# Where the step of two stands in eight matmul passes of a chunk: in what TensorE reads, or in what it writes

## The chip, the cores and the metric

The kernel runs on one core of a Trainium2 chip. The metric is the device time of one execution in microseconds (us); the kernel before was timed in three runs, with a median of 1824.02 us (1823.7 to 1825.31). A profiled execution of it took 1823.94 us.

## The reference, cut to what matters

The input `x` is 16 images of 256 channels and 64 x 64 pixels, in fp32. A shared branch works on channels 0 to 127, a mixture of experts (2 of 4 per image) on channels 128 to 255; a last 1x1 product joins the two.

```python
h     = silu(dwconv3(x_s, sw_dw) * sbn1_s + sbn1_b)        # shared branch, 128 channels
out_s = silu(conv1x1(h, sw_pw) * sbn2_s + sbn2_b)
def expert(...):                                           # 4 experts, 256 hidden channels
    h = silu(conv1x1(x_d, we) * s1 + b1)
    h = silu(dwconv3(h, wd) * s2 + b2)                     # 3x3, one filter per channel
    return conv1x1(h, wp) * s3 + b3 + x_d
out_d = einsum('ebchw,be->bchw', eouts, gate)              # gate: top 2 of a softmax per image
out   = conv1x1(concat([out_s, out_d]), pw) * bn_s + bn_b + x
```

## The kernel before, in words

An image is cut into 4 chunks of 16 rows, so that there are 64 chunks of 1024 pixels (`PX`); every 1x1 product of a chunk is made in two halves of 512 pixels (`HALF`), and each fp32 matmul of the program is two records in the trace, two passes over its 512 columns.

The two chosen experts have 4 blocks of 128 hidden channels. The 3x3 convolution of blocks 0 and 1 is done by VectorE (`tap`, L755, into the PSUM tiles `acc`), that of block 2 by ScalarE and GpSimd (`product`, L612; `add`, L438). That of block 3 (`PE_BLOCK`), and that of the shared branch, is done on TensorE (`slot_conv`, L843): 32 small matmuls on tiles of 64 x 32, for a chunk and a branch. They work on pairs of rows and pairs of columns: a result comes off the convolution with its pixels ordered by row parity `o`, then column parity `q`, then pair of rows `m`, then pair of columns `x`. ScalarE drains it (L644 for block 3, L652 for the shared branch), and SyncE's DMAs bring it into `h2[:, 3]` and `h2s` in that same order, `(o q m x)`.

Two products read these tiles. `shared_pointwise` (L867, called spw here) reads `h2s` in two matmuls. `proj` (L895) sums the four blocks over two halves, row parity 1 and then 0; blocks 0 to 2 are read as rows of 64 pixels, and block 3 through `natural`, so that all four add up in the same order of pixels, `(m x q)`, in one run of 512 PSUM columns. That is 4 matmuls of a chunk which read through `natural`: two in spw, and the one of block 3 in each half of `proj`, 8 passes in the trace.

All matmuls share two PSUM tiles of 1024 columns, `mm[0]` and `mm[1]`, in turn (`plan_psum`): a group may begin when the group two before it has been drained. The order of every engine's work is written out by hand. TensorE's is `PE_ORDER`: expand 0, final 0, expand 3, shared convolution, final 1, expand 2, convolution of block 3, (router, once in 4 chunks), proj, expand 1, spw; each item has a lag in chunks. `ACT_ORDER`, `DVE_ORDER`, `POOL_ORDER` and `SP_ORDER` do the same for the others. The drains that matter here:

- expand 1 (L829) is drained by ScalarE (L585), spw by ScalarE (`shared_out`, L661, which writes `out_s`), proj by VectorE (`expert_sum`, L768, one instruction for a half, into `out_d`), the two finals (L907) by VectorE (`output`, L781).
- `final` needs `out_s` and `out_d`. After spw TensorE makes expand 0, which needs expand 1 drained, and then final 0, which needs `out_s`.

The views of the PSUM tile that the drains read have their pixels in the natural order in a half, and are not touched by the change.

Of the kernel before, what the change touches and what calls it, by code (L numbers as in the profile page):

```python
# [13 lines left out]
P = 128  # L14
# [5 lines left out]
HALF = PX // 2  # L20
# [19 lines left out]
PAIRS = ROWS // 2  # L40
IMG_PAIRS = H // 2
CPAIRS = W // 2
# [17 lines left out]
S_SPW = 0  # L60
# [66 lines left out]
def last_chunk(k):  # L127
    return k % CHUNKS == CHUNKS - 1
# [20 lines left out]
def moe_conv_kernel(nc, x, xs, experts, shared, out):  # L149
    with ExitStack() as ctx:  # L150
        def sb(name, shape, dt=F32):
            return ctx.enter_context(nc.sbuf_tensor(name, [P, *shape], dt))
# [14 lines left out]
        h2 = sb("h2", [BLOCKS, PX])  # L167
        h2s = sb("h2s", [PX])
# [4 lines left out]
        proj_w = sb("proj_w", [2, K, 256])  # L173
        stat = sb("stat", [S_LEN])
# [117 lines left out]
        def by_parity(t):  # L292

            return t.rearrange("p (m o x) -> p o m x", o=2, x=W)

        def natural(t, o):

            return t.rearrange("p (o q m x) -> p o m x q", o=2, q=2, m=PAIRS)[:, o]

        block = ctx.enter_context(nc.Block())  # L300

# [513 lines left out]
        def _(pe):  # L815
            def drained(group):

                name, *rest = plan[group][1]
                s, value = drain[name](*rest)
                return s, value  # L820
# [41 lines left out]
            def shared_pointwise(k):  # L862
                ps = mm[plan[("spw", k)][0]]
                pe.wait_ge(*drained(("spw", k)))
                pe.wait_ge(h2sn_in, 16 * PARTS * (k + 1))
                for o in range(2):
                    mmul = nc.tensor.matmul(ps[:, HALF * o:HALF * (o + 1)], stat[:, S_SPW:S_SPW + P], natural(h2s[:], o),  # L867
                                            start=True, stop=True)
                mmul.then_inc(pe_spw, 1)

            def proj(k):
                par = (k // CHUNKS) % 2
                ps = mm[plan[("proj", k)][0]]
                pe.wait_ge(*drained(("proj", k)))
                guests = [(name, k + ahead) for name, ahead in AHEAD.items() if last_chunk(k + ahead) and k + ahead < STEPS]
                for name, last in guests:
                    if name == "router":
                        router(last)
                    else:
                        logits(last)  # L880
                pe.wait_ge(pool_route, N_POOL * (k // CHUNKS + 1))
                for half in (1, 0):
                    if half == 0:
                        for guest_of in guests:
                            pe.wait_ge(*drain[guest_of[0]](guest_of[1]))
                    cols = slice(HALF * half, HALF * (half + 1))
                    for b in range(BLOCKS):
                        if b == PE_BLOCK:
                            pe.wait_ge(h2n_in, 16 * PARTS * (k + 1))
                        else:  # L890
                            pe.wait_ge(act_h2[b], k + 1)
                        src = by_parity(h2[:, b])[:, half]
                        if b == PE_BLOCK:
                            src = natural(h2[:, b], half)
                        mmul = nc.tensor.matmul(ps[:, cols], proj_w[:, par, b // 2, P * (b % 2):P * (b % 2 + 1)], src,  # L895
                                                start=(b == 0), stop=(b == BLOCKS - 1))
                    mmul.then_inc(pe_proj, 1)

# [12 lines left out]
            def router(k):  # L911
                if not guest("router", k) and plan[("router", k)][1]:
                    pe.wait_ge(*drained(("router", k)))
                pe.wait_ge(act_sum, k + 1)
                for c in range(CHUNKS):
                    mmul = nc.tensor.matmul(small("router", k)[0:R, 0:1], stat[:, S_RW1:S_RW1 + R], xsum[:, c:c + 1],  # L916
                                            start=(c == 0), stop=(c == CHUNKS - 1))
                mmul.then_inc(pe_router, 1)

            def logits(k):  # L920

                if not guest("logit", k) and plan[("logit", k)][1]:
                    pe.wait_ge(*drained(("logit", k)))
                pe.wait_ge(act_hid, k // CHUNKS + 1)
                nc.tensor.matmul(small("logit", k)[:, 0:E], hid[0:R + 1, :].broadcast_to([R + 1, P]),  # L925
                                 stat[0:R + 1, S_RW2:S_RW2 + E], start=True, stop=True).then_inc(pe_logit, 1)

            def step(k):
                for name, *arg, lag in PE_ORDER:
                    if not present(k + lag):  # L930
                        continue
                    if name == "proj":
                        proj(k + lag)
                    elif name == "expand":
                        expand(k + lag, *arg)
                    elif name == "final":
                        final(k + lag, *arg)
                    elif name == "conv":
                        conv(k + lag)
                    elif name == "sconv":  # L940
                        shared_conv(k + lag)
                    elif name == "spw":
                        shared_pointwise(k + lag)
                    elif name == "router" and last_chunk(k + lag) and not guest(name, k + lag):
                        router(k + lag)
                    elif name == "logit" and last_chunk(k + lag) and not guest(name, k + lag):
                        logits(k + lag)
# [3 lines left out]
            ps = mm[plan[("bias", 0)][0]]  # L951
            for m in range(2):
                mmul = nc.tensor.matmul(ps[:, E * m:E * (m + 1)], pw_s[:, 1, P * m:P * (m + 1)], stat[:, S_B3:S_B3 + E],
                                        start=True, stop=True)
# [114 lines left out]
```

## Time and profile before

| | |
|---|---|
| median of 3 runs | 1824.02 us |
| the profiled execution's own time | 1823.94 us |
| its span in the trace | 1822.1 us |
| TensorE matmuls busy | 1769.7 us (97%) |
| VectorE busy | 1592.0 us (87%) |
| ScalarE busy | 1569.0 us (86%) |
| GpSimd busy | 1291.7 us (71%) |
| DMA queue q1, share of 16 engines | 67.0% |
| TensorE's granted clock | 0.999 of full speed |

Busy time is the union of an engine's records. A matmul's record begins when its columns begin to stream and ends when the last result is out, so records of neighbours overlap: the time that a pass takes from the next is read from one start to the next, not from its length. PEld is the load of weights, which runs beside the matmul ahead of it, and its starts are listed one by one.

### The profile page before, as it was taken

The numbers are of one execution on the slowest core, as the hardware profiler recorded it, in microseconds if no ns is written. First come the engines' busy times: TensorE is split into PE (matmuls) and PEld (weight loads), VectorE is DVE, ScalarE is ACT, GpSimd is POOL, SyncE is SP. The second block draws the span as 40 slices with busy tenths as digits, with TensorE's granted clock in tenths as the row PEclk, the third lists the DMA queues.
The fourth block names the chain that finished last, engine by engine and source line by source line (L and its number), as shares of the span: only waits on it lengthen the run. The fifth ranks groups of instructions, "written<-read, shape, count | busy, mean of one in ns | idle before, by whom it ended". The sixth has DMA issues, their size and how long they took to land.

```text
span 1822.1 us, 33418 instructions
## 1 busy us (share of the span) xinstructions
PE 1769.7 (97%) x11684; PEld 783.1 (43%) x11684; DVE 1592.0 (87%) x1476; ACT 1569.0 (86%) x1890; POOL 1291.7 (71%) x948
## 2 busy tenths in 40 slices
PE   4799999999999999999999999999999999999997
PEld 1344444444444444444444444444444444444442
DVE  1889989899898989989989898988989899898895
ACT  4998898888888988988988988988988988888873
POOL 1877777777767767777777777777777777777672
PEclk9999999999999999999999999999999999999999
DMA  6756767667676766867667676766767667666552
GB/s 216 228 197 201 244 214 228 220 220 220 221 235 203 238 219 196 250 210 229 216 213 232 215 230 215 234 209 217 237 205 241 217 204 244 191 215 199 180 187 104
DMA packets 207671, 391.45 MB, mean 215 GB/s; under 512 B 23056, under 2 KB 154128, under 8 KB 199312
## 3 DMA queue, kind: packets, MB, share of 16 engines
q1 hardware_dynamic: 207504, 389.31, 67.0%
q8 instruction: 94, 1.54, 0.3%
q14 instruction: 73, 0.60, 0.1%
HBM read 185.80 MB, written 67.11 MB: 139 GB/s over the span
## 4 chain that ended last, share of the span: by engine, by line
PE 93%; DVE 3%; ACT 1%; issue 1%; DMA 1%; SPq 0%; POOL 0%; DVEq 0%; ACTq 0%; POOLq 0%
PE mm L895 26%; PE mm L907 24%; PE mm L829 24%; PE mm L843 13%; PE mm L867 7%; DVE acc L755 2%; DMA x_sum<-x 1%; ACT prod L612 0%; PE mm L925 0%; DMA sel<-experts 0%; PE mm L916 0%; DVE x_d L781 0%; ACT h L635 0%; ACT x_sum L554 0%; ACT h L585 0%
## 5 line engine op out<-in xcount | busy, mean ns | idle before, releaser
L438 POOL TENSOR_TENSOR part_sum<-part_sum,prod 128x1008 f32<-128x1008 f32 (+3 forms) x512 | 1189.0, 2322 | 461.2 <-ACT prod L612 435.9
L755 DVE SCALAR_TENSOR_TENSOR acc<-h,sel,acc 128x1008 f32<-128x1008 f32 (+3 forms) x1024 | 1249.7, 1259 | 16.1 <-ACT h L585 7.0
L612 ACT ACTIVATE prod<-h,sel 128x1008 f32<-128x1008 f32 (+3 forms) x512 | 569.1, 1126 | 0.0
L829 PE MATMUL mm<-x_d,sel 128*128 128x512 f32 x1024 | 484.7, 597 | 19.5 <-DMA sel<-experts 10.3
L895 PE MATMUL mm<-h,proj_w 128*128 128x512 f32 x1024 | 484.6, 626 | 4.0 <-ACT h L635 2.9
L585 ACT ACTIVATE h<-mm,sel 128x1024 f32<-128x1024 f32 x192 | 231.0, 1203 | 109.1 <-PE mm L829 109.0
L829 PEld LDWEIGHTS mm<-x_d,sel 128*128 128x128 f32 x1024 | 195.8, 192 | 292.9 <-issue 244.4
L895 PEld LDWEIGHTS mm<-h,proj_w 128*128 128x128 f32 x1024 | 189.4, 190 | 248.2 <-issue 244.6
L907 PE MATMUL mm<-out_s,pw_s 128*128 128x512 f32 x512 | 247.3, 605 | 5.8 <-ACT out_s L661 4.2
L907 PE MATMUL mm<-out_d,pw_s 128*128 128x512 f32 x512 | 240.6, 592 | 0.0
L635 ACT ACTIVATE h<-acc,sel 128x1024 f32<-128x1024 f32 x128 | 153.9, 1202 | 14.5 <-DVE acc L755 12.8
L907 PEld LDWEIGHTS mm<-out_d,pw_s 128*128 128x128 f32 x512 | 97.3, 190 | 122.4 <-issue 122.4
L867 PE MATMUL mm<-h2s,stat 128*128 128x512 f32 x256 | 148.5, 703 | 0.0
L781 DVE SCALAR_TENSOR_TENSOR x_d<-mm,fbias,x_d 128x1024 f32<-128x1024 f32 x64 | 82.2, 1284 | 75.7 <-PE mm L907 75.7
L907 PEld LDWEIGHTS mm<-out_s,pw_s 128*128 128x128 f32 x512 | 91.7, 189 | 125.9 <-issue 70.2
L644 ACT ACTIVATE conv_out<-mm,sel 128x256 f32<-128x256 f32 x256 | 142.4, 556 | 0.0
L661 ACT ACTIVATE out_s<-mm,stat 128x1024 f32<-128x1024 f32 x64 | 77.1, 1205 | 70.9 <-PE mm L867 70.9
L768 DVE SCALAR_TENSOR_TENSOR out_d<-x_d,gate_sum,mm 128x512 f32<-128x512 f32 x128 | 95.3, 745 | 41.2 <-PE mm L895 41.2
L843 PE MATMUL mm<-x_slot,stat 64*32 64x256 f32 x4096 | 125.5, 379 | 1.6 <-ACT h L585 1.5
L843 PE MATMUL mm<-h_slot,sel 64*32 64x256 f32 x4096 | 125.3, 379 | 1.0 <-ACT sconv_out L652 1.0
L746 DVE TENSOR_SCALAR acc<-h,sel 128x1024 f32<-128x1024 f32 x64 | 82.3, 1286 | 47.0 <-ACT h L635 33.2
L652 ACT ACTIVATE sconv_out<-mm,stat 128x256 f32<-128x256 f32 x256 | 123.0, 566 | 0.0
(61 smaller groups left out, 874.2 us busy)
## 6 DMA issues: line engine op xcount, KB each, us to landing
x_slot<-xs SPq DMA_DIRECT2D x64, 1056.0 KB, 5.5
h_slot<-h_rows SPq DMA_DIRECT2D x512, 132.0 KB, 2.7
x_sum<-x SPq DMA_DIRECT2D x64, 512.0 KB, 6.7
x_d<-x SPq DMA_DIRECT2D x64, 512.0 KB, 4.3
h<-conv_out SPq DMA_DIRECT2D x256, 128.0 KB, 2.2
h2s<-sconv_out SPq DMA_DIRECT2D x256, 128.0 KB, 2.0
x_res<-x SPq DMA_DIRECT2D x64, 512.0 KB, 3.9
out<-x_res SPq DMA_DIRECT2D x64, 512.0 KB, 2.9
```

The lines of the kernel that those rows point to most:

```text
L438: nc.gpsimd.tensor_tensor(total, total, prod[:, (n - 1) % PRODS, rows, x0:x1], ALU.add).then_inc(pool_add, 1)
L585: nc.scalar.activation(h[:, b, ROWS * c:ROWS * (c + 1), :].rearrange("p y w -> p (y w)"), src, ACT.Silu, bias=bias, scale=scale).then_inc( ...
L612: nc.scalar.activation(dst[:, r0 - ROWS * c:r1 - ROWS * c, x0:x1], h[:, POOL_BLOCK, r0 + dy:r1 + dy, x0 + dx:x1 + dx], ACT.Copy, scale=wei ...
L635: nc.scalar.activation(h2[:, b, :], src.rearrange("p y w -> p (y w)"), ACT.Silu, bias=weights(par, b // 2, X_B2 + b % 2), scale=weights(pa ...
L644: nc.scalar.activation(conv_out[:, j, :], mm[plan[("conv", k)][0]][:, QUARTER * j:QUARTER * (j + 1)], ACT.Silu, bias=weights(par, 1, X_TB ...
L652: nc.scalar.activation(sconv_out[:, j, :], mm[plan[("sconv", k)][0]][:, QUARTER * j:QUARTER * (j + 1)], ACT.Silu, bias=stat[:, S_TB + j:S_ ...
L755: nc.vector.scalar_tensor_tensor(dst, src, w, dst, ALU.mult, ALU.add).then_inc(dve_tap[b], 1)
L829: mmul = nc.tensor.matmul(ps[:, HALF * n:HALF * (n + 1)], weights(par, b // 2, X_EXP + P * (b % 2), P), x_d[:, par, ROWS * c + ROWS // 2 * ...
L843: mmul = nc.tensor.matmul(ps[32 * gc:32 * (gc + 1), at:at + QUARTER], w[rows, 32 * (2 * g + d):32 * (2 * g + d + 1)], slots[rows, g, :, d: ...
L867: mmul = nc.tensor.matmul(ps[:, HALF * o:HALF * (o + 1)], stat[:, S_SPW:S_SPW + P], natural(h2s[:], o), start=True, stop=True)
L895: mmul = nc.tensor.matmul(ps[:, cols], proj_w[:, par, b // 2, P * (b % 2):P * (b % 2 + 1)], src, start=(b == 0), stop=(b == BLOCKS - 1))
L907: mmul = nc.tensor.matmul(ps[:, HALF * n:HALF * (n + 1)], pw_s[:, half, P * m:P * (m + 1)], src[:, HALF * n:HALF * (n + 1)], start=(half = ...
```

## The change

`natural` no longer interleaves the two column parities when it reads: for a given row parity it gives `(q m x)`, which is one run of 512 elements. In its place the destination in PSUM is taken apart by the new `columns`: result `(q, m, x)` is written to PSUM column `(m x q)`, so that 256 results go to every second column, and then 256 to the columns between. What stands in PSUM at the end is the same, and so is every other instruction.

```diff
         def natural(t, o):
-            return t.rearrange("p (o q m x) -> p o m x q", o=2, q=2, m=PAIRS)[:, o]
+            return t.rearrange("p (o q m x) -> p o q m x", o=2, q=2, m=PAIRS)[:, o]
+
+        def columns(t):
+
+            return t.rearrange("p (m x q) -> p q m x", q=2, x=CPAIRS)
...
                 for o in range(2):
-                    mmul = nc.tensor.matmul(ps[:, HALF * o:HALF * (o + 1)], stat[:, S_SPW:S_SPW + P], natural(h2s[:], o),
+                    mmul = nc.tensor.matmul(columns(ps[:, HALF * o:HALF * (o + 1)]), stat[:, S_SPW:S_SPW + P], natural(h2s[:], o),
                                             start=True, stop=True)
...
-                        src = by_parity(h2[:, b])[:, half]
+                        src, dst = by_parity(h2[:, b])[:, half], ps[:, cols]
                         if b == PE_BLOCK:
-                            src = natural(h2[:, b], half)
-                        mmul = nc.tensor.matmul(ps[:, cols], proj_w[:, par, b // 2, P * (b % 2):P * (b % 2 + 1)], src,
+                            src, dst = natural(h2[:, b], half), columns(dst)
+                        mmul = nc.tensor.matmul(dst, proj_w[:, par, b // 2, P * (b % 2):P * (b % 2 + 1)], src,
                                                 start=(b == 0), stop=(b == BLOCKS - 1))
```

## Rows read from the trace of the kernel before

**Rows 1.** The page, part 1 (busy time) and part 4 (chain).
```profile
PE 1769.7 (97%) x11684; PEld 783.1 (43%) x11684; DVE 1592.0 (87%) x1476; ACT 1569.0 (86%) x1890; POOL 1291.7 (71%) x948
...
PE 93%; DVE 3%; ACT 1%; issue 1%; DMA 1%; SPq 0%; POOL 0%; DVEq 0%; ACTq 0%; POOLq 0%
```

**Rows 2.** Chain of waits, one period: start us, us taken, what.
```profile
869.45 3.63 PE mm L907 x8
...
876.69 7.50 PE mm L895 x16
...
885.91 2.16 PE mm L867 x4
888.07 1.72 PE mm L829 x4
889.78 3.43 PE mm L907 x8
...
896.82 3.20 PE mm L907 x7
```

**Rows 3.** Weight loads one by one, proj to final 0: start us, length, engine, line.
```profile
908.46 0.19 PEld L895 LDWEIGHTS mm<-h,proj_w 128*128 128x128 f32 x1 [0.24 <-issue]
...
910.60 0.19 PEld L895 LDWEIGHTS mm<-h,proj_w 128*128 128x128 f32 x1 [0.24 <-issue]
911.14 0.19 PEld L829 LDWEIGHTS mm<-x_d,sel 128*128 128x128 f32 x1 [0.35 <-issue]
911.68 0.19 PEld L829 LDWEIGHTS mm<-x_d,sel 128*128 128x128 f32 x1 [0.35 <-issue]
...
913.40 0.19 PEld L867 LDWEIGHTS mm<-h2s,stat 128*128 128x128 f32 x1 [0.24 <-issue]
...
915.01 0.19 PEld L829 LDWEIGHTS mm<-x_d,sel 128*128 128x128 f32 x1 [0.35 <-ACT h L585]
915.55 0.19 PEld L829 LDWEIGHTS mm<-x_d,sel 128*128 128x128 f32 x1 [0.35 <-issue]
...
917.07 0.39 PEld L907 LDWEIGHTS mm<-out_s,pw_s 128*128 128x128 f32 x2 [0.47 <-ACT out_s L661]
```

**Rows 4.** Single line L867 and L895: duration ns min/median/max.
```profile
L867 PE MATMUL mm<-h2s,stat x256: 699/703/707, 87.5 to 1807.3; 128*128 128x512 f32 x128
...
L895 PE MATMUL mm<-h,proj_w x1024: 592/592/707, 78.4 to 1805.2; 128*128 128x512 f32 x171
```

**Rows 5.** Groups by shape, ScalarE: busy us, mean ns, idle us before and releaser.
```profile
L585 ACT ACTIVATE h<-mm,sel 128x1024 f32<-128x1024 f32 x192 | 231.0, 1203 | 109.1 <-PE mm L829 109.0
...
L644 ACT ACTIVATE conv_out<-mm,sel 128x256 f32<-128x256 f32 x256 | 142.4, 556 | 0.0
...
L591 ACT ACTIVATE h_rows<-mm,sel 128x512 f32<-128x512 f32 x128 | 93.4, 782 | 26.0 <-PE mm L829 26.0
...
L661 ACT ACTIVATE out_s<-mm,stat 128x1024 f32<-128x1024 f32 x64 | 77.1, 1205 | 70.9 <-PE mm L867 70.9
```

**Rows 6.** Groups by shape, VectorE.
```profile
L768 DVE SCALAR_TENSOR_TENSOR out_d<-x_d,gate_sum,mm 128x512 f32<-128x512 f32 x128 | 95.3, 745 | 41.2 <-PE mm L895 41.2
...
L781 DVE SCALAR_TENSOR_TENSOR x_d<-mm,fbias,x_d 128x1024 f32<-128x1024 f32 x64 | 82.2, 1284 | 75.7 <-PE mm L907 75.7
```

**Rows 7.** Timeline of ScalarE after proj, with the idle time before in brackets.
```profile
913.60 1.20 ACT L585 ACTIVATE h<-mm,sel 128x1024 f32<-128x1024 f32 x1 [1.18 <-PE mm L829]
915.75 1.21 ACT L661 ACTIVATE out_s<-mm,stat 128x1024 f32<-128x1024 f32 x1 [0.95 <-PE mm L867]
```

**Rows 8.** Timeline of VectorE, the drain of proj's second half in another chunk.
```profile
884.23 0.75 DVE L768 SCALAR_TENSOR_TENSOR out_d<-x_d,gate_sum,mm 128x512 f32<-128x512 f32 x1 [0.50 <-PE mm L895]
```

**Rows 9.** Chain of waits, last 100 us.
```profile
1738.72 2.16 PE mm L867 x4
...
1747.27 2.51 DVE acc L755 x3
...
1798.35 7.54 PE mm L895 x16
```

## The prediction

> **What bounds the kernel now.** I read the page first. TensorE's matmuls are busy for 97% of the span, and the chain that ended last lies on TensorE for 93% of it [rows 1]. Next the chain of waits over one period, to see whether that holds inside a chunk: from final 1 to the next final 1 every piece is a TensorE piece, laid end to end, and the period is 896.82 - 869.45 = 27.37 us [rows 2]. VectorE (87%) and ScalarE (86%) each have about 3 us of idle time in a period: ScalarE (109.1 + 26.0 + 70.9) / 64 = 3.2 us [rows 5], VectorE at least (41.2 + 75.7) / 64 = 1.8 us in two of its waits [rows 6]. So time taken from a TensorE pass is time taken from the kernel, as long as these idle times are not used up.
>
> Then the passes themselves. A weight load begins as the pass ahead of it begins, so loads are the clock of the passes. Five passes of proj that read rows of 64 pixels take 910.60 - 908.46 = 2.14 us, 0.428 us each. The pass of block 3 that begins at 910.60, and the next one, take 0.54 us each, and the four passes of spw take 915.55 - 913.40 = 2.15 us, 0.5375 us each [rows 3]. The lengths say the same: 703 ns for every pass of spw, 592 ns for most of proj and 707 for the longest of it [rows 4]; a difference of 111 ns. The chain agrees with both: four passes of spw take 2.16 us and four of expand 1.72 [rows 2]. All have 512 columns and 128 rows. What differs is the read: those of 0.54 us jump between two runs for each element.
>
> **The change part by part.**
>
> *The read becomes one run.* The 8 passes of 0.54 us in a chunk (4 of spw, 2 in each half of proj) then read as final does, whose eight take 3.43 us, 0.429 each [rows 2]. Worth 0.5375 - 0.428 = 0.1095 us a pass, 0.876 us a chunk, if the write costs nothing. The bounds of this term: nothing if the write is as slow as the read was, 0.876 us if it is free.
>
> *The write goes in steps of two.* No matmul of the trace writes so, so I bound it by what else touches PSUM. ScalarE reads it in steps of two at L591, 512 elements in 782 ns. Contiguous reads take 556 ns for 256 and 1203 for 1024, 0.842 ns an element, which puts 512 at 772 ns [rows 5]: the step costs 10 ns in 782, so the bank serves a new pair of words each 0.842 ns. A fast pass delivers a column each 428 / 512 = 0.836 ns: the same pace. At ScalarE's pace the pass would take 431 ns. That is the lower end, within 3 ns of no cost. VectorE takes (1284 - 745) / 512 = 1.053 ns for an element of PSUM [rows 6]; were that the pace of the bank for words that don't share a pair, a pass would take 539 ns. The upper end is that each column needs the pair read and then written, since a pass adds to what is there: two accesses of 0.842 ns, 862 ns a pass. I take the lower end, since L591 is the one row with this very step, in these very banks (it drains the same `mm` tiles). Below 428 ns nothing goes: no row has a 512-column pass below that.
>
> The Trainium skill speaks against it. Its page Advanced Engine Details and Errata, section Memory Cachelines, says that PSUM has lines of 8 bytes, two fp32 values, and that any non-contiguous pattern there slows matmuls significantly. It gives no price; by it the gain would be cut or turned round, and it stands beside the last two rivals below. The row at L591 shows no such loss, but for a read, and by another engine.
>
> *Instructions, waits, DMAs.* No count changes, and no semaphore. SyncE's `unshuffle` DMAs wait for spw and for proj to have read their tiles; both come earlier.
>
> *What is late next.* Take the time from spw's first pass at 913.40. Expand 0 behind it needs expand 1 drained by ScalarE, which ran from 913.60 for 1.20 us to 914.80 [rows 7]. From a drain to the load that waits for it takes 0.11 us: `out_s` was done at 915.75 + 1.21 = 916.96 and final 0's load began at 917.07 [rows 3, 7]. So expand 0's load may begin at 914.91. Before, it began at 915.01, with the fourth pass of spw; afterwards that pass begins at 913.40 + 3 x 0.428 = 914.68, the load waits 0.23 us, takes 0.19 and ends at 915.10, and spw ends at 915.11. The wait is covered by the pass in front of it with 0.01 us to spare. `out_s` for final 0 comes 1.2 us after spw's end and has four passes of expand 0 as cover, as before; that interval starts at spw's end, and does not change. If the cover over expand 0 fails by 0.1 us, it is 6 us in the whole; if all that spw gives is eaten there, 0.436 x 61 = 27 us.
>
> ScalarE waits 1.18 us for expand 1 and 0.95 us for spw [rows 7]; both shrink by 0.44, and neither to nothing. VectorE waits for the last half of proj, in a chunk where its taps are widest for only 0.50 us [rows 8]; proj gives 0.438, and 0.06 us is left. Were VectorE late there, spw has expand 1's four passes (1.72 us) over it.
>
> *The sum.* The chain leaves TensorE with the finals of chunk 60 (its spw at 1738.72) and runs on VectorE from before 1747.27 until proj of the last chunk at 1798.35 [rows 9]. Chunks 61 and 62 are therefore off the chain; 62 chunks count: 62 x 0.876 = 54.3 us. From the profiled execution's 1823.94 us that leaves 1769.6; I add 0.4 us for covers that fail now and then: 1770. This execution is 0.08 us below the median of 1824.02 us, so the same number stands for the median.
>
> **The rivals.**
>
> 1. *The covers fail.* ScalarE or VectorE becomes what TensorE waits for behind spw or proj. For it: 0.01 us under expand 0, 0.06 us of idle on VectorE [rows 3, 7, 8]. Against: 3.2 us of idle on ScalarE in a period against 0.876 taken. Between 6 and 27 us come back: 1776 to 1797, and 1787 in the middle.
>
> 2. *The write costs what the read did.* Pairs are served at VectorE's pace, 539 ns a pass: +0.0015 x 8 x 62 = +0.7 us, 1825. For it: 1.053 ns an element at L768 and L781 [rows 6], and the pace of the passes through `natural`, 537.5 / 512 = 1.05 ns an element, is the same number; the SBUF side evidently serves one scattered element in that time, and PSUM may too. Against: L591.
>
> 3. *Slower.* Each column written alone needs its pair twice, in all 8 passes: 862 ns in place of 537.5, +0.325 x 8 x 62 = +161 us, 1985. TensorE is the bound already, so all of it counts. It decides from 537.5 ns a pass upward: beyond that the change loses. For it: six of the eight passes at least add to a column already written (both of block 3, and the second of each of spw's matmuls). Against: the contiguous passes do the same additions at 0.836 ns a column without a sign of it, and one access for a pair of columns would still be 1.67 ns; I know of no row that shows two in 0.84.
>
> 4. *The change doesn't do what it says*: the longer passes came from something else than the jumps, such as DMA writes into `h2s`. Against: 699 to 707 ns in all 256 passes of spw, whatever else runs [rows 4]. No change, 1824.
>
> **How the numbers follow.** Forecast 0.62, own range 1766 to 1776. Covers fail 0.08. Write as slow as the read 0.12. Slower 0.16. Nothing done 0.02. A difference within 0.2% (3.6 us) is about what a measurement can't tell from none. Faster by more: 0.62 + 0.08 = 0.70, with 0.01 taken off for a write that costs nearly the old read: 0.69. Within: 0.12 + 0.02 + 0.01 = 0.15. Slower: 0.16. The range has to leave out no more than 0.2: it leaves out rival 3 (0.16) and reaches from 1765, a little under the sum for a period that loses more idle time than I see, to 1827.
>
> **What the profile after would show.** Loads in spw 0.43 us apart and spw's passes 592 ns long; four passes of spw 1.72 us in the chain, 16 of proj 7.06; a period of 26.5 us; ScalarE's wait for expand 1 near 0.75 us and for spw near 0.5; TensorE still the chain until chunk 60. A load of expand 0 that waits about 0.47 us for L585, with no gap between the passes. Wrong would be: spw's passes at 0.54 (rival 2) or near 0.86 (rival 3), or passes at 0.43 with gaps behind spw (rival 1).

## The result, and the profile after

The kernel after takes 1783.82 us (median of 4 runs, 1783.66 to 1784.47) against 1824.66 us before beside it; the ratio is 0.9777, 95% interval 0.976 to 0.9794. That is 40.8 us less, where I had forecast 54 and 1770 us. It lies inside the range, but outside the forecast's own of 1766 to 1776 us, and 3 us below the middle of rival 1, to which I had given a chance of 0.08.

The page's busy times (part 1) and its chain (part 4), which answer to [rows 1]:

```profile
PE 1720.2 (97%) x11684; PEld 783.1 (44%) x11684; DVE 1596.3 (90%) x1476; ACT 1571.9 (88%) x1890; POOL 1292.4 (73%) x948
...
PE 79%; DVE 12%; issue 5%; ACT 2%; DMA 1%; SPq 0%; POOL 0%; DVEq 0%; ACTq 0%; POOLq 0%
PE mm L911 22%; PE mm L833 20%; PE mm L899 19%; PE mm L847 13%; DVE acc L759 7%; PE mm L871 5%; DVE hit L725 2%; DVE out_d L772 1%; DVE x_res L785 1%; DMA x_sum<-x 1%; ACT prod L616 1%; ACT h L589 0%; PE mm L929 0%; DMA sel<-experts 0%; ACT h L639 0%
```

TensorE's share of the chain fell from 93% to 79%, and VectorE's rose from 3% to 12%, with `hit` among its lines. That is VectorE's comparison of the experts' ranks (`place`), 8 elements once an image, and I had not looked at it. The passes did what the forecast said; single lines (duration ns min/median/max), answering to [rows 4]:

```profile
L871 PE MATMUL mm<-h2s,stat x256: 592/592/631, 86.4 to 1767.2; 128*128 128x512 f32 x128
...
L899 PE MATMUL mm<-h,proj_w x1024: 592/592/1061, 77.7 to 1765.5; 128*128 128x512 f32 x171
```

Every pass of spw has the length of the contiguous ones, 592 ns, where it had 703. The chain of waits (start us, us taken, what) shows what they brought, and what came in:

```profile
875.96 3.63 PE mm L911 x8
...
883.48 7.06 PE mm L899 x16
...
892.26 1.72 PE mm L871 x4
893.98 1.72 PE mm L833 x4
...
902.73 3.63 PE mm L911 x8
...
909.97 0.32 PE mm L929 x2
...
910.31 0.04 DVE logit L711
...
919.30 1.94 DVE hit L725
```

Proj takes 7.06 us where it took 7.50, and spw 1.72 where it took 2.16 [rows 2]; expand 0 starts at 893.98 with no gap behind spw, so the cover with 0.01 us to spare held. The period from 875.96 to 902.73 is 26.77 us with 0.28 of the router in it. But at 910.3 the chain goes over to VectorE. I worked out the periods from the starts of proj, chunk by chunk; they repeat with the image (4 chunks), and these are medians of chunks 4 to 55, with the last two intervals beside them (us):

```
start of proj(k) to proj(k+1)    k%4=0   k%4=1   k%4=2   k%4=3   k=61    k=62
before                           27.37   27.65   27.68   27.40   24.29   20.62
after                            26.49   26.77   26.80   27.41   25.47   20.32
```

Three periods of four gained 0.88 us, the 0.876 of the sum. The fourth, which carries the routing work of an image, gained nothing, 14 times (k = 3 to 55). The waits (us in total, times, longest) name the place:

```profile
ACT h L589 <- PE mm L833: 81.7, 123, 1.8
DVE x_d L785 <- PE mm L911: 76.4, 62, 2.1
...
DVE out_d L772 <- PE mm L899: 15.8, 19, 5.6
...
PE mm L847 <- DVE x_res L785: 9.3, 14, 0.7
```

The last line stands only in the list of after: 14 times TensorE waits to begin the shared convolution until VectorE has drained final 0. In the same list the wait of VectorE's `out_d` for proj fell from 41.2 us to 15.8 [rows 6], the idle time of which I had expected 0.06 us a period to be left. The fourth period in the timeline of VectorE (start us, us, what):

```profile
910.31 0.16 DVE L711 COPY logit<-mm 128x4 f32<-128x4 f32 x1 [0.26 <-PE mm L929]
...
917.42 0.74 DVE L772 SCALAR_TENSOR_TENSOR out_d<-x_d,gate_sum,mm 128x512 f32<-128x512 f32 x1
...
919.21 2.03 DVE L725 TENSOR_TENSOR hit<-rank,stat 128x8 f32<-128x8 f32 x1
921.16 3.61 DVE L759 SCALAR_TENSOR_TENSOR acc<-h,sel,acc 128x1008 f32<-128x1008 f32 x3
924.68 1.28 DVE L750 TENSOR_SCALAR acc<-h,sel 128x1024 f32<-128x1024 f32 x1
925.87 1.28 DVE L759 SCALAR_TENSOR_TENSOR acc<-h,sel,acc 128x1024 f32<-128x1024 f32 x1
927.06 1.28 DVE L785 SCALAR_TENSOR_TENSOR x_res<-mm,fbias,x_res 128x1024 f32<-128x1024 f32 x1
```

then GpSimd and TensorE in the same stretch:

```profile
916.25 0.20 POOL L454 TENSOR_TENSOR rank<-above 128x4 f32<-128x4 f32 x1
916.40 4.81 POOL L442 TENSOR_TENSOR part_sum<-part_sum,prod 128x1008 f32<-128x1008 f32 x2
921.32 0.20 POOL L454 TENSOR_TENSOR idx_terms<-hit,stat 128x8 f32<-128x8 f32 x1
```

```profile
925.83 1.98 PE L833 MATMUL mm<-x_d,sel 128*128 128x512 f32 x4
928.48 1.96 PE L847 MATMUL mm<-x_slot,stat 64*32 64x256 f32 x64 [0.67 <-DVE x_res L785]
```

From the logits at 910.31 to the drain of final 0 at 927.06 + 1.28 = 928.34 VectorE works without a pause, and in that time `hit` takes 2.03 us for 8 elements. Its end, 921.24, is that of GpSimd's pair of adds, 916.40 + 4.81 = 921.21. TensorE had finished expand 3 and then waited 0.67 us. The single line of `hit` in after gives its length in all images (ns min/median/max); the 167 ns are the first, at 18.7 us, long before the first of these adds:

```profile
L725 DVE TENSOR_TENSOR hit<-rank,stat x16: 167/2030/2051, 18.7 to 1564.0; 128x8 f32<-128x8 f32 x16
```

The kernel before has the same stretch, in the timelines of VectorE and GpSimd:

```profile
932.05 0.16 DVE L707 COPY logit<-mm 128x4 f32<-128x4 f32 x1 [0.26 <-PE mm L925]
...
939.55 0.75 DVE L768 SCALAR_TENSOR_TENSOR out_d<-x_d,gate_sum,mm 128x512 f32<-128x512 f32 x1 [0.30 <-PE mm L895]
...
941.35 1.63 DVE L721 TENSOR_TENSOR hit<-rank,stat 128x8 f32<-128x8 f32 x1
...
948.80 1.28 DVE L781 SCALAR_TENSOR_TENSOR x_res<-mm,fbias,x_res 128x1024 f32<-128x1024 f32 x1
```

```profile
938.15 4.81 POOL L438 TENSOR_TENSOR part_sum<-part_sum,prod 128x1008 f32<-128x1008 f32 x2
```

From 932.05 to 948.80 + 1.28 = 950.08 it is 18.03 us, and after the change 928.34 - 910.31 = 18.03 us. The first part of this chain is timed by GpSimd: its adds end 10.91 us after the logits before the change (942.96 - 932.05) and 10.90 us after it, and `hit` ends with them. From the end of `hit` to the drain it is 7.10 us of VectorE's own work in both. None of that holds a pass of spw or proj. Faster proj passes took away VectorE's pause of 0.30 us for proj and let it reach `hit` 0.40 us sooner, and `hit` then took 0.40 us longer (1.63 to 2.03), to the end of the same add. Before the change this chain was already as long as TensorE's own work in that period, to 0.03 us, so it took the whole 0.88.

The rest of what is missing lies at the end, where the chain is VectorE's anyway. TensorE in the timeline, and the windows about it (us, busy us of the engines, granted clock as PEclk):

```profile
1725.31 1.96 PE L847 MATMUL mm<-x_slot,stat 64*32 64x256 f32 x64
1729.71 2.46 PE L911 MATMUL mm<-out_s,pw_s 128*128 128x512 f32 x4 [2.45 <-DVE x_res L785]
1731.97 3.14 PE L911 MATMUL mm<-out_d,pw_s 128*128 128x512 f32 x4
...
1757.25 8.80 PE L899 MATMUL mm<-h,proj_w 128*128 128x512 f32 x16 [2.98 <-ACT h L639]
```

```profile
1725.00:1731.00 6.00, 3.55 (x68) 1.83 (x68) 6.00 (x6) 5.88 (x8) 4.76 (x3) 1.00 0.37 119
1731.00:1735.00 4.00, 4.00 (x6) 1.35 (x4) 3.37 (x3) 0.60 (x1) 2.27 (x1) 0.57 0.55 219
```

After a wait of 2.45 us the granted clock fell: 0.57 is the mean of a stretch that is mostly at 1.2 GHz in place of 2.4, and eight passes of final 1 took 5.3 us in place of 3.6. The interval k = 61 is 1.18 us longer than before for it. That it is the clock, the runs e4_both_flat, e7_write_64 and e9_pairs below show, whose passes are as fast: TensorE waited as long in this place, kept its clock (1.00 in 1731:1735 of e4_both_flat), and the interval was 24.28 or 24.29 us, as before the change. So a wait of 2.45 us doesn't decide it, and what does stays open. The clock fell again in the last proj, 16 passes of which took 8.80 us in place of 7.06.

The profiled execution of the kernel before kept its clock in both places, after waits of 1.60 and 2.42 us. But e2_before_one_input and e6_before_single, which have the passes of the kernel before, lost it in the last proj too. TensorE's timeline of before, e2_before_one_input and e4_both_flat:

```profile
1798.35 7.54 PE L895 MATMUL mm<-h,proj_w 128*128 128x512 f32 x16 [2.42 <-ACT h L635]
```

```profile
1798.98 9.24 PE L894 MATMUL mm<-h,proj_w 128*128 128x512 f32 x16 [2.42 <-ACT h L635]
```

```profile
1729.46 1.98 PE L911 MATMUL mm<-out_s,pw_s 128*128 128x512 f32 x4 [2.44 <-DVE x_res L785]
```

So the 1.7 us of the last proj can't be put down to the change. The account of the span: 47 intervals x 0.88 = +41.4 us, 14 of nothing, -1.18 + 0.30 at k = 61 and 62, +0.7 at the start, -0.8 from the start of the last proj to the end, with the clock's 1.7 in it: 40.4; the spans differ by 1822.1 - 1781.8 = 40.3.

### The profile page after: what moved, and what is told of

Same layout as the page of the kernel before. It is cut to its first block, busy times and chain, and to the rows that moved or that the text cites. A ratio compares the mean times of both kernels' runs of the same rounds, so it can differ in the third digit from the quotient of the medians.

```text
span 1781.8 us, 33418 instructions
## 1 busy us (share of the span) xinstructions
PE 1720.2 (97%) x11684; PEld 783.1 (44%) x11684; DVE 1596.3 (90%) x1476; ACT 1571.9 (88%) x1890; POOL 1292.4 (73%) x948
## 4 chain that ended last, share of the span: by engine, by line
PE 79%; DVE 12%; issue 5%; ACT 2%; DMA 1%; SPq 0%; POOL 0%; DVEq 0%; ACTq 0%; POOLq 0%
PE mm L911 22%; PE mm L833 20%; PE mm L899 19%; PE mm L847 13%; DVE acc L759 7%; PE mm L871 5%; DVE hit L725 2%; DVE out_d L772 1%; DVE x_res L785 1%; DMA x_sum<-x 1%; ACT prod L616 1%; ACT h L589 0%; PE mm L929 0%; DMA sel<-experts 0%; ACT h L639 0%
## 5 line engine op out<-in xcount | busy, mean ns | idle before, releaser
L899 PE MATMUL mm<-h,proj_w 128*128 128x512 f32 x1024 | 458.2, 601 | 4.1 <-ACT h L639 3.0
L871 PE MATMUL mm<-h2s,stat 128*128 128x512 f32 x256 | 120.4, 592 | 0.0
L595 ACT ACTIVATE h_rows<-mm,sel 128x512 f32<-128x512 f32 x128 | 93.4, 782 | 20.8 <-PE mm L833 20.6
L772 DVE SCALAR_TENSOR_TENSOR out_d<-x_d,gate_sum,mm 128x512 f32<-128x512 f32 x128 | 95.3, 744 | 17.7 <-PE mm L899 15.8
```

The lines of the kernel that those rows point to most:

```text
L871: mmul = nc.tensor.matmul(columns(ps[:, HALF * o:HALF * (o + 1)]), stat[:, S_SPW:S_SPW + P], natural(h2s[:], o), start=True, stop=True)
L899: mmul = nc.tensor.matmul(dst, proj_w[:, par, b // 2, P * (b % 2):P * (b % 2 + 1)], src, start=(b == 0), stop=(b == BLOCKS - 1))
```

## The experiments

Theory A was that the loss is the fourth period's, through place (`hit`); theory B, that it is the cover behind spw (part of rival 1 as I had written it). Theories C and D differ on when `hit` waits for GpSimd: C, whenever it reads what GpSimd wrote or writes beside it; D, only if its work can be split in two.

**e1_one_input**: `hit` with one SBUF input.

```diff
-                nc.vector.tensor_tensor(hit[:], rank[:].unsqueeze(1).broadcast_to([P, K, E]),
-                                        stat[:, S_PLACE:S_PLACE + K * E].rearrange("p (s e) -> p s e", s=K),
-                                        ALU.is_equal).then_inc(dve_route, 1)
+                nc.vector.tensor_scalar(hit[:, 0], rank[:], 0.0, None, ALU.is_equal)
+                nc.vector.tensor_scalar(hit[:, 1], rank[:], 1.0, None, ALU.is_equal).then_inc(dve_route, 1)
```

> The kernel after, with VectorE's comparison of `rank` (place, one tensor_tensor with two SBUF inputs, 2.03 us once an image) made by two tensor_scalar with one SBUF input each; the result is the same. Theory A: the 14 us that are missing are lost in one period of four, where VectorE's routing work makes it the bound, and most of that work is this one instruction, which waits for the GpSimd add beside it (it ends 0.03 us after the add in every image). Then the two short ones take about 0.3 us together, the fourth period falls from 27.41 to 26.5 us, and the kernel takes 1783.8 - 14 x 0.9 = 1771 (1769 to 1774). Theory B: the loss is the cover over expand 0 behind spw; no change, 1784. Theory C: it waits for GpSimd whatever its inputs are; the two take 2 us again, 1784.

1783.83 us, ratio 0.9783 (0.9767 to 0.9799): nothing gained, and the fourth period 27.49 us. VectorE's timeline:

```profile
918.80 2.07 DVE L725 TENSOR_SCALAR hit<-rank 128x4 f32<-128x4 f32 x1
920.78 0.15 DVE L726 TENSOR_SCALAR hit<-rank 128x4 f32<-128x4 f32 x1
```

The first of the two waits as the old one did, the second, as large, takes 0.15 us. So the number of SBUF inputs isn't what makes it wait. This left A open: its means had failed, and C still stood.

**e2_before_one_input**: the same edit in the kernel before.

> The kernel before with the same edit of place alone. Theory A: before the change the fourth period is 27.40 to 27.43 us against 27.37 of TensorE's work, so VectorE costs 0.05 x 15 us there: 1823.5 to 1824.5, no difference that can be measured. If the instruction costs its 1.6 us in the kernel before already (nothing hides it), 15 x 1.3 = 20 us less, 1804.

1825.84 us, ratio 1.0013 (1.0003 to 1.0023), above what was expected: the second instruction lengthens VectorE's chain, and the fourth period went from 27.40 to 27.49 us, 15 x 0.09 = 1.3 us, half of the 2.55 between the medians. The profiled execution also has the slow last proj shown above, 9.24 us against 7.54; whether that is the other half, the medians can't show. That 0.09 us on VectorE came out as 0.09 of the period shows that VectorE paced it before the change.

**e3_spw_only** and **e11_proj_only**: half of the change each.

```diff
 # e3
-                            src, dst = natural(h2[:, b], half), columns(dst)
+                            src = h2[:, b].rearrange("p (o q m x) -> p o m x q", o=2, q=2, m=PAIRS)[:, half]
```

e11_proj_only undoes `shared_pointwise` instead: it reads `h2s` with the same jumps and writes one run.

> The kernel after with block 3 of proj undone: it reads in jumps and writes one run again, and spw alone has the change. Theory A: three periods of four give 4 x 0.1095 = 0.44 us, the fourth nothing: 1824.3 - 47 x 0.44 = 1803.6 (1802 to 1806). Theory B, the cover over expand 0 eats what spw gives: 1815 to 1824.

> The counterpart of e3_spw_only: block 3 of proj changed, spw as before. Theory A: 0.44 us in three periods of four, nothing in the fourth: 1802 to 1806, and with e3_spw_only's gain that is the gain of the whole change, so that the covers behind spw and behind proj cost nothing.

e3_spw_only: 1804.75 us, ratio 0.9896 (0.9879 to 0.9912). e11_proj_only: 1801.01 us in one run, 1823.14 before beside it. In both the four periods are 26.93, 27.2, 27.2 and 27.4 us: each half gives 0.44 us in three of four and nothing in the fourth. So spw keeps all that it gives, and theory B is refuted; the two gains, 18.5 and 22.1 us, make 40.6 together. Most of what parts the two is the end, and there the clock: the interval k = 61 is 25.47 us in e3_spw_only, as after the change, and 24.29 in e11_proj_only, as before it; and the last proj has lost its clock in e3_spw_only (9.24 us) and kept it in e11_proj_only (7.11).

**e4_both_flat**, **e7_write_64**, **e8_read_2**, **e10_both_step**: the access patterns apart from each other. All keep 512 columns. In each the pixels of block 3 and of the shared branch end in another order than those of the other blocks, so none of the four computes what the reference does; they are here for the time of their passes.

```diff
 # in columns, all four; after the change:
-            return t.rearrange("p (m x q) -> p q m x", q=2, x=CPAIRS)
 # e4 and e8: write one run
+            return t
 # e7: write in steps of 64
+            return t.rearrange("p (m n) -> p n m", n=2 * CPAIRS)
 # e10: write in steps of two
+            return t.rearrange("p (q n) -> p n q", n=2)
 # in natural, all four; after the change:
-            return t.rearrange("p (o q m x) -> p o q m x", o=2, q=2, m=PAIRS)[:, o]
 # e4 and e7: read one run
+            return t.rearrange("p (o n) -> p o n", o=2)[:, o]
 # e8: read in steps of 2
+            return t.rearrange("p (o n q) -> p o q n", o=2, q=2)[:, o]
 # e10: read in jumps of 1 KB, as before the change
+            return t.rearrange("p (o q m x) -> p o m x q", o=2, q=2, m=PAIRS)[:, o].rearrange("p m x q -> p (m x) q")
```

> The kernel after with one run read and one run written (so the pixels of block 3 and of the shared branch are added in another order than the others'): the floor of what the passes can give. If the write in steps of two is free, spw's passes take 592 ns as they do after the change and the kernel 1783.8, within 1 us. If the step costs a little, this one is below it by 512 times the difference of a pass.

> The kernel after, writing PSUM in steps of 64 elements (256 bytes) in place of 2, reading one run; the pixels of block 3 and the shared branch are added in another order. If what counts is only that no two neighbours in time share a pair of words, the step's width changes nothing: spw's passes 592 ns, kernel 1784. If wide steps meet another cost than steps of two: over 592 ns; at 703 the kernel takes about 1824.

> The kernel after, reading SBUF in steps of two elements (8 bytes) and writing one run; the order of pixels changes as in e7. If reads are served in pieces of 16 bytes, each piece still gives two elements: 592 ns a pass, 1784. If only whole runs are at full pace: 703 ns a pass as in the jumps of 1 KB, about 1824.

> The kernel after, reading in jumps of 1 KB as before the change and writing in steps of two as after it (the pixels of block 3 and the shared branch come in another order). If read and write go side by side, the pass takes the longer of the two: 703 ns in the record, and the kernel 1824. If their costs add, more than 703 ns; with a write that costs nothing by itself (e4_both_flat) both give the same, so above 703 would be an interaction.

spw's line in e4_both_flat, e7_write_64, e8_read_2 and e10_both_step:

```profile
L871 PE MATMUL mm<-h2s,stat x256: 592/592/633, 86.4 to 1767.4; 128*128 128x512 f32 x128
```

```profile
L871 PE MATMUL mm<-h2s,stat x256: 592/592/632, 86.9 to 1766.5; 128*128 128x512 f32 x128
```

```profile
L871 PE MATMUL mm<-h2s,stat x256: 609/612/613, 87.2 to 1776.3; 128*128 128x512 f32 x128
```

```profile
L871 PE MATMUL mm<-h2s,stat x256: 700/703/705, 87.9 to 1807.9; 128*128 128x512 f32 x128
```

e4_both_flat took 1783.59 us, ratio 0.9781 (0.9765 to 0.9797), the same as the change, and its four periods are those of the kernel after to 0.01 us: the write in steps of two is free to what can be measured. e7_write_64 (1784.21 us, one run) has 592 ns too, so a step of 64 costs no more. e10_both_step has 703 ns and 1824.48 us (one run): the read alone sets it. e8_read_2 is between: 612 ns, 20 more than a run and 91 fewer than the jumps, and 1792.84 us (one run). Neither of its two expectations held.

**e5_single** and **e6_before_single**: place in instructions of one element.

```diff
 ...
+                for s in range(K):
+                    for e in range(E):
+                        one = nc.vector.tensor_scalar(hit[:, s, e:e + 1], rank[:, e:e + 1], float(s), None, ALU.is_equal)
+                one.then_inc(dve_route, 1)
```

> The kernel after, place made by eight tensor_scalar of one element each (4 ranks x 2 places), the same result. Run e1_one_input showed that one SBUF input is no cure: its first tensor_scalar of 4 elements took 2.06 us, its second 0.156 when GpSimd was idle. Then place takes 8 x 0.09 = 0.7 us in place of 2.03, VectorE's fourth period gets 1.3 us shorter, TensorE bounds it again (26.49 us and up to 0.03 more in place of 27.41), and the kernel takes 1783.8 - 14 x 0.9 = 1771 (1769 to 1774), which also shows theory A (the lost 14 us lie in the fourth periods). Theory C, any VectorE instruction reading what GpSimd wrote, or writing there, waits for the add: 2 us again and 0.6 on top, 1784 to 1793.

> The kernel before with the same edit of place. Theory A: TensorE bounds its fourth period but for 0.03 to 0.06 us, so VectorE's 0.9 us less give at most 0.05 x 15: 1822.5 to 1824, no difference that can be measured; the gap to e5_single is then 1823.3 - 1771 = 52 us, the 54.3 of the sum less the tail. If place costs its full time in the kernel before too: 1805.

e5_single: 1771.15 us (1769.57 to 1771.52), ratio 0.9707 (0.9691 to 0.9723), 12.7 us better than the change alone. Its fourth period is 26.49 us. VectorE's timeline, and GpSimd's add that runs beside it:

```profile
912.27 1.22 DVE L760 SCALAR_TENSOR_TENSOR acc<-h,sel,acc 128x960 f32<-128x960 f32 x1
913.40 0.57 DVE L727 TENSOR_SCALAR hit<-rank 128x1 f32<-128x1 f32 x8
...
920.15 1.28 DVE L786 SCALAR_TENSOR_TENSOR x_res<-mm,fbias,x_res 128x1024 f32<-128x1024 f32 x1 [0.27 <-PE mm L912]
```

```profile
910.61 4.82 POOL L442 TENSOR_TENSOR part_sum<-part_sum,prod 128x1008 f32<-128x1008 f32 x2
```

Eight comparisons take 0.57 us while the pair of adds runs, and VectorE waits again (0.27 us) for TensorE's final 0. e6_before_single: 1823.88 us, ratio 0.9996 (0.9986 to 1.0005), no difference; its fourth period is 27.36 us, the 0.04 less that TensorE's own work leaves. The same edit is worth nothing before the change and 12.7 us after it: theory A is shown.

**e9_pairs**: as small, but of two elements.

```diff
 ...
+                    for e in range(0, E, 2):
+                        two = nc.vector.tensor_scalar(hit[:, s, e:e + 2], rank[:, e:e + 2], float(s), None, ALU.is_equal)
```

> As e5_single, but place in four tensor_scalar of two elements each: work as small, yet each can be split in two. Theory D (a split instruction needs the port that GpSimd's add holds): the first of them waits for the add, about 2 us, and the fourth period stays at 27.4 to 27.5 us; the kernel 1784. If it was the small size of e5_single's instructions, or their number, that avoided the wait: 4 x 0.08 us, a fourth period of 26.5 and 1771.

1785.75 us in one run, the fourth period 27.62 us. VectorE, and GpSimd beside it:

```profile
921.07 2.26 DVE L727 TENSOR_SCALAR hit<-rank 128x2 f32<-128x2 f32 x4
```

```profile
918.28 4.82 POOL L442 TENSOR_TENSOR part_sum<-part_sum,prod 128x1008 f32<-128x1008 f32 x2
```

The four end at 923.33; the first of them, by its own record 2.04 to 2.06 us in the last 14 images, ends with the pair of adds at 923.10. Two elements wait and one doesn't, with the same tiles read and written: theory C, that reading what GpSimd wrote or writing beside it is what waits, is refuted. D is borne out in what it forecast; that the wait is for a port is inferred from this, no record shows a port. The Trainium skill's page SBUF — State Buffer, section Who interferes with whom, names such a port: VectorE and GpSimd share a pair of ports under an exclusive lock, which VectorE needs with two SBUF inputs or in a mode that uses both ports, which a tensor_scalar can enter. By it e1's edit need not help, and the trace agrees, with 2.03 us for the one comparison after the change and 2.07 for the first of e1's two.

## Why the prediction was right, and where it fell short

The passes gained what the forecast said, and in three periods of four the kernel gained it too. But the forecast missed by 13.8 us, and the result is inside the range only because the range had been drawn wide enough for the rivals. Step by step:

- *The read becomes one run, 0.1095 us a pass.* Right: 703 to 592 ns in every pass of spw, 0.88 us a period.
- *The write at ScalarE's pace, within 3 ns of nothing.* Right: e4 and e7. Rivals 2 and 3 are refuted by both, and rival 4 by e10, in which the jumps alone bring the 703 ns back. The Trainium skill's rule that a non-contiguous pattern in PSUM slows matmuls significantly (Advanced Engine Details and Errata, Memory Cachelines) is not borne out for these fp32 passes, at 0.836 ns a column: 592 ns in steps of 1, 2 and 64.
- *The cover over expand 0, 0.01 us to spare.* Right: no gap in the chain, and e3 and e11 add up.
- *VectorE, "in a chunk where its taps are widest for only 0.50 us".* This step failed. The tightest chunk is not the one with the widest taps but the fourth, in which VectorE also makes five small instructions on the logits and `hit`. There it waited only 0.30 us for the second half of proj before the change (the line at 939.55), less than the 0.438 that proj gives, and its chain of 18.03 us, through `hit` and GpSimd's add, had no room at all. I counted idle time as a mean over 64 periods, and read a timeline of a chunk without this work.
- *The sum, 62 chunks x 0.876.* Mis-sized by that: 47 intervals gained, 14 did not (-12.3 us, which e5 gives back: 12.7), and the clock's fall at k = 61 took 1.18 us. The 0.4 us that I added for covers that fail stood for all of this. With `hit` out of the way the sum nearly stands: e5_single took 1771.15 us where 1770 was forecast, with both falls of the clock in its trace.
- *Rival 1* had the right kind (VectorE becomes what TensorE waits for, 6 to 27 us back) and the wrong place: it waits at the shared convolution, for the drain of final 0, not behind spw or proj.
- *The tail.* Right that VectorE has it and that the intervals k = 61 and 62 give nothing (24.28 and 20.62 us in e4_both_flat, which kept its clock there, 24.29 and 20.62 before); the fall of the clock was not foreseen.

## What to carry to other kernels

When a matmul must reorder its columns, put the step on the PSUM side and read SBUF in one run, if its passes are fp32: the write took steps of 2 and of 64 for nothing, and the read paid 25% from start to start for its jumps (0.5375 against 0.428 us). Before a gain on the bound engine is summed over a loop, look at the period that carries the extra work: the second engine's idle time is worth its smallest value, not its mean. And look at an instruction of a few elements that takes microseconds: `hit` waited inside its own record, where no list of waits shows it.

## What the runs showed of the hardware that I had not expected

- A VectorE comparison of 2, 4 or 8 fp32 elements from SBUF to SBUF took 1.4 to 2.1 us while GpSimd added beside it, and ended within 0.03 us of GpSimd's instruction; with no add beside it 8 elements took 0.17 us. In instructions of one element it took 0.14 to 0.15 us each in the record, 0.57 for eight, beside the same add.
- Reading SBUF in steps of two fp32 elements costs a pass of 512 columns 20 ns (592 to 612), jumps of 1 KB 111 ns (592 to 703). Writing PSUM in steps of 2 or 64 costs nothing, nor do steps of 2 under the jumping read (703 ns either way).
- TensorE's granted clock fell to 1.2 GHz for a few us in the thinly filled end of the kernel after, twice in the last 60 us, where it had waited 2.45 and 2.98 us; that cost 1.2 us at the first place and 1.7 at the second. Waits of the same length gave both outcomes: after 2.44 us e4_both_flat kept its clock and e1_one_input lost it, and after 2.42 us the kernel before kept it and e2_before_one_input lost it.
